# Two layers' attention in one program of 64 slots instead of two programs of 32

**Profile.** One profiled execution on the slowest core, in us unless ns is written; L12 is line 12 of the kernel. 1 busy time (PEld: TensorE's weight loads), 2 busy tenths in 40 slices (PEclk: granted clock), 3 DMA queues, 4 the chain that ended last, 5 costly groups with the idle time before them and its releaser, 6 DMA issues. The chain is left out here.

```text
span 1551.3 us, 21115 instructions
## 1 busy us (share of the span) xinstructions
PE 1335.9 (86%) x7315; PEld 651.9 (42%) x7327; DVE 958.2 (62%) x1649; ACT 850.9 (55%) x1489; POOL 421.0 (27%) x639
## 2 busy tenths in 40 slices
PE   7989874799999999999638999999998799980398
PEld 4545430233434334333314544555544344430287
DVE  5343425688887887883229777776773343997632
ACT  3434330576676777777214655556564444869431
POOL 0000000013443444344623333333232000656300
PEclk9999985899999999999758999999998899995599
DMA  8665647232342433434230143333420000316032
GB/s 276 237 235 202 237 168 175 73 91 64 89 128 75 112 99 97 123 90 125 63 135 2 46 105 102 97 107 104 125 71 29 14 0 0 163 81 244 27 105 85
DMA packets 87914, 170.73 MB, mean 110 GB/s; under 512 B 14585, under 2 KB 49156, under 8 KB 86276
## 3 DMA queue, kind: packets, MB, share of 16 engines
q1 hardware_dynamic: 87812, 169.42, 35.4%
HBM read 108.27 MB, written 60.31 MB: 109 GB/s over the span
## 5 line engine op out<-in xcount | busy, mean ns | idle before, releaser
L1195 DVE TENSOR_REDUCE b_neg_max<-b_score 128x1 f32<-128x512 f32 (+3 forms) x864 | 538.8, 662 | 199.4 <-PE b_score L790 109.4
L1004 ACT ACTIVATE b_probs<-b_exp 128x512 f32<-128x512 f32 (+1 forms) x864 | 462.7, 583 | 297.0 <-PE b_exp L813 296.3
L790 PE MATMUL b_score<-k_stack,q_stack 97*128 97x512 bf16 (+3 forms) x1024 | 360.1, 357 | 47.5 <-issue 20.9
L813 PE MATMUL b_exp<-q_stack,k_stack 100*128 100x512 bf16 (+3 forms) x1024 | 344.9, 344 | 20.0 <-DMA q_stack<-b_max_rows 14.9
L834 PE MATMUL b_av<-b_probs,values 128*17 128x512 f32 (+3 forms) x2048 | 229.5, 520 | 2.9 <-POOL b_probs L1089 1.6
L790 PEld LDWEIGHTS b_score<-k_stack,q_stack 97*128 97x128 bf16 x1024 | 101.1, 99 | 281.5 <-DVE b_neg_max L1195 143.0
L1110 POOL CAST b_max_parts<-b_neg_max 128x16 bf16<-128x16 f32 x64 | 12.6, 196 | 549.8 <-DVE b_neg_max L1195 549.0
L813 PEld LDWEIGHTS b_exp<-q_stack,k_stack 100*128 100x128 bf16 x1024 | 99.9, 99 | 103.3 <-ACT b_probs L1004 27.1
L1089 POOL TENSOR_SCALAR_AFFINE_SELECT b_probs<-b_probs 128x512 f32<-128x512 f32 x96 | 63.1, 657 | 198.1 <-ACT b_probs L1004 197.7
L793 PE MATMUL b_score<-diag_qk,minus_big 128*128 128x128 bf16 x512 | 115.5, 227 | 0.0
L1737 PE MATMUL f_down<-f_w_downT,f_tmp 128*128 128x256 f32 x384 | 85.8, 388 | 4.6 <-DVE f_tmp L1414 4.6
(11 more groups left out here) (209 smaller groups left out, 1779.2 us busy)
## 6 DMA issues: line engine op xcount, KB each, us to landing
q_stack<-s_q SPq DMA_DIRECT2D x384, 64.0 KB
s_k<-a_part_k SPq DMA_DIRECT2D x48, 256.0 KB, 4.4
k_stack<-s_k SPq DMA_DIRECT2D x64, 192.0 KB
s_up<-f_up SPq DMA_DIRECT2D x6, 1536.0 KB, 5.1
s_va<-a_va SPq DMA_DIRECT2D x16, 544.0 KB, 4.0
values<-s_va SPq DMA_DIRECT2D x16, 544.0 KB, 4.1
a_mask_q<-mask_in SPq DMA_DIRECT2D x8, 1024.0 KB, 7.4
k_stack<-s_k SPq DMA_DIRECT2D x64, 128.0 KB
```

Of the source, the lines that this page charges most:

```text
L790: mm = pe.matmul(o, q, KS[half][0:R_MAX, h, 0:w], start=True, stop=not general)
L813: mm = pe.matmul(o, k, QS[half][0:NSTACK, h, q0:T], start=True, stop=not general)
L1004: nc.scalar.activation(probs[kc][:, h0:h0 + m, q0:T], exp_bank[n % RINGS][:, 0:m * w].rearrange("p (h n) -> p h n", h=m), ACT.Exp).then_in ...
L1195: nc.vector.tensor_reduce(neg_max[u][:, qt, h0:h0 + m], score_bank[n % RINGS][:, 0:m * w].rearrange("p (h n) -> p h n", h=m), AX.X, ALU.ma ...
```

**Old kernel.**

| what | value |
|---|---|
| time, median of 3 runs | 1550.6 us (1548.69 to 1552.26) |
| the profiled execution's own time | 1552.98 us |
| its span | 1551.3 us, 21,115 instructions |
| PE busy | 1335.9 us, 86% |
| DVE busy | 958.2 us, 62% |
| ACT busy | 850.9 us, 55% |
| POOL busy | 421.0 us, 27% |
| GpSimd operations of layer 0's after-work, mean | a bias onto x 2.36 us; root 1.04 us with 0.23 us ahead; one of four normalisations 0.55 us; clip 2.79 us; rounding constant 1.04 us; query rest 2.13 us |
| PE, 400 to 712 us, 21 slots | quantised product 6.0 us for 5 batches; a transpose of the normalised x takes 0.158 us of busy time (12.6 us for 80) |

**Computes.**

```python
B, S, D, H = 8, 512, 256, 16
x = x + attention0(_layernorm(x), ctx_1024, ctx_1024, mask)   # masked, with biases
x = x + ternary_ffn(_layernorm(x))     # x_int = clip(round(x / scale), -127, 127); x_int * scale @ w.T + bias
x = x + attention1(_layernorm(x), ctx_1024, ctx_1024)         # causal: keep j < i, and (0, 0)
x = x + gated_ffn(_layernorm(x))       # 4-bit block weights; every activation rounded by its global maximum
# attention: softmax(q k^T / 4) v over 16 heads of 16, then @ W_o + b_o
```

**Change tried.** The two calls become one, whose slots run from -2 to 73. Layer 1's slot 0 is slot 32, so that its first maxima are made in slots 30 and 31, and layer 0's remaining after-work runs in slots 33 to 40. The temporaries of the after-work lie in parts of `normed` and of the turned weights' tensor. The network's weights are loaded in slot 41, quantised in slots 42 to 50, two operations a slot, and turned in slots 46, 48 and 52. Stacks are fetched seven slots ahead in both layers. Layer 1's program stands inside the branch on `general`. On GpSimd the after-work is dealt between the four cuts of a slot.

```diff
-def attention_phase(nc, dram, scratch, const, w, layer, stacks, normed=None, tops=None, ffn=None):
+def attention_phase(nc, dram, scratch, const, w, normed, tops, ffn):
...
-            XB = sb("x_biased", [P, TT, D], F32)
-            XN = sb("xn", [P, TT, D], F32)
-            XN2 = sb("xn2", [P, TT, D], F32)
-            XQT = sb("xqT", [P, DC, T], BF16)
-            X2 = sb("x2", [P, TT, D], F32)
...
-            part = sb("part", [P, PARTS, DC, T], BF16)
...
+        part = ffn.turned_to["down"][:, :, :].rearrange("p f d -> p (f d)").bitcast(BF16).rearrange("p (i c n) -> p i c n", i=PARTS, c=DC)
...
+        XB, XN, XN2, X2 = (room(i, TT) for i in (1, 2, 3, 4))
+        XT, full = (room(i, DC) for i in (5, 6))
+        XQT = normed[:, 7, 0:TT * D // 2].bitcast(BF16).rearrange("p (c n) -> p c n", c=DC)
...
-        LAST = NB * G - 1
-        RING = 2 * G
-        LEAD = RING - 1 if layer == 0 else G
+        LAYER = NB * G
+        LAST = 2 * LAYER - 1
+        RING = 2 * G
+        LEAD = RING - 1
...
+        def behind(t):
+
+            n = t - 1 - G
+            return n // LAYER, n // G % NB, n % G
...
+        QUANTIZE = {42 + n // 2: [m for m in range(18) if m // 2 == n // 2] for n in range(18)}
+        FFN_TURNS = {46: (0, 1, 2), 48: (3, 4, 5), 52: (6, 7, 8)}
+        FFN_LOAD = 41
...
+                if t >= RING - LEAD and there(t + LEAD):
+                    n, g = (t + LEAD) // G, (t + LEAD) % G
+                    sp.wait_ge(exp_full, exponents_through(t + LEAD - RING, TT - 1))
+                    if n >= NB and g == 0:
+                        sp.wait_ge(q_stored, 16 * PARTS * (n - NB + 1))
+                    fetch_stacks(n, g)
...
+                if t == FFN_LOAD:
+                    sp.wait_ge(x_stored[0], 16 * NB)
+                    ffn.load(sp)
...
-                        if layer == 1 and known(t) and t in (2, 3, 4) and s in (3, 8, 13):
-                            ffn.turn(pe, work, 3 * (t - 2) + s // 5)
...
+                        if t in FFN_TURNS and s in (3, 8, 13):
+                            if s == 3:
+                                pe.wait_ge(by_dve[1], ND[1] * (b + 1))
+                            ffn.turn(pe, work, FFN_TURNS[t][s // 5])
...
+                for kc in range(TT):
+                    if there(t) and layer_of(t) == 1:
+                        cut(t, kc)
+                    if l == 1 and j == 1 and kc == 0:
+                        root(1, b)
+                    if l == 0:
+                        after(b, j, kc)
+                    if e is not None:
+                        queries(e, j, kc)
...
-            attention_phase(nc, dram, scratch, const, w, 0, (QS, KS, VA, stack_landed, values_landed))
...
-        attention_phase(nc, dram, scratch, const, kept, 1, (QS, KS, VA, stack_landed, values_landed), normed, kept["tops_x"], weights)
+        attention_phase(nc, dram, scratch, const, w, normed, tops_x, weights)
```

More of the change, by code:

```diff
@@ L540, in attention_phase @@
         work_rows = work[:, :].rearrange("p (t d) -> p t d", t=2)
+        QS, KS = ([sb(f"{n}_stack{i}", [NSTACK, H, T], BF16) for i in range(2)] for n in "qk")
+        VA = two("values", [P, TT, H, VW], F32)
+        DQ = two("dq", [P, TT, T], BF16)
         probs = [sb(f"probs{i}", [P, 4, T], F32) for i in range(TT)]
@@ L557, in attention_phase, with room @@
         less_mean = sb("less_mean", [P, TT], F32)
-        if layer == 0:
-            XB = sb("x_biased", [P, TT, D], F32)
-            XN = sb("xn", [P, TT, D], F32)
-            XN2 = sb("xn2", [P, TT, D], F32)
-            XQT = sb("xqT", [P, DC, T], BF16)
-            X2 = sb("x2", [P, TT, D], F32)
-            XT = sb("xT", [P, DC, T], F32)
-            full = sb("full", [P, DC, T], F32)
-            part = sb("part", [P, PARTS, DC, T], BF16)
[L567 to L572, removed]
+        less_magic = sb("less_magic", [P, 1], F32)
+        part = ffn.turned_to["down"][:, :, :].rearrange("p f d -> p (f d)").bitcast(BF16).rearrange("p (i c n) -> p i c n", i=PARTS, c=DC)
+        def room(i, c):
+            return normed[:, i, :].rearrange("p (c n) -> p c n", c=c)
+        XB, XN, XN2, X2 = (room(i, TT) for i in (1, 2, 3, 4))
+        XT, full = (room(i, DC) for i in (5, 6))
+        XQT = normed[:, 7, 0:TT * D // 2].bitcast(BF16).rearrange("p (c n) -> p c n", c=DC)
+        preset, rows_set = sem("preset"), sem("rows_set")
+        stack_landed = [[sem(f"stack_landed{i}{g}") for g in range(G)] for i in range(2)]
+        values_landed = [sem(f"values_landed{i}") for i in range(2)]
         masks_landed = [sem(f"masks_landed{i}") for i in range(2)]
@@ L575, in attention_phase @@
         exp_full, exp_done = sem("exp_full"), sem("exp_done")
[L576 removed]
+        probs_cut = sem("probs_cut")
         av_done = sem("av_done")
@@ L589, in attention_phase @@
[L589 to L594, removed]
-        NQ = 4
[L596 to L601, removed]
@@ L602, in attention_phase @@
-        EXP_FILLS = [(kc, h, shared[TT - 1 - kc] if causal else 1) for kc in range(TT) for h in range(0, 4, shared[TT - 1 - kc] if causal else 1)]
-        FILLS = len(MAX_FILLS)
-        def fill_of(fills, s):
+        after_full, by_act, by_dve, x_landed, x_stored, ln_stat, ln_var, ln_root, ln_out = (
+            [sem(f"{n}{l}") for l in range(2)] for n in ("after_full", "by_act", "by_dve", "x_landed", "x_stored", "ln_stat", "ln_var", "ln_root", "ln_out"))
+        var_out = sem("var_out")
+        query_full, query_out, x_biased, x2_biased, quantized, q_stored, clipped = (
+            sem(n) for n in ("query_full", "query_out", "x_biased", "x2_biased", "quantized", "q_stored", "clipped"))
@@ new lines, in attention_phase, with there @@
+        rest_out, second_out, third_out = sem("rest_out"), sem("second_out"), sem("third_out")
+        topped = sem("topped")
+        NF = (8, 4)
+        NA = ND = (4, 2)
+        NQ = 4
+        NLN = (2, 1)
+        LAYER = NB * G
+        LAST = 2 * LAYER - 1
+        RING = 2 * G
+        LEAD = RING - 1
+        STEPS = 4 * TT
+        PRESETS = 3
+        ROWS_SET = 16 * 4
+        NLOADS = 10
+        SLOTS = range(-2, LAST + 10)
+        TURN_MAX, TURN_OUT = 5, 10
+        def there(t):
+            return 0 <= t <= LAST
@@ new lines, in layer_of @@
+        def layer_of(t):
+            return t // LAYER
+        widths, MAX_FILLS, EXP_FILLS = [], [], []
+        for layer in range(2):
+            widths.append([P * (n + 1) if layer else T for n in range(TT)])
+            shared = [{P: 4, 2 * P: 2}.get(x, 1) for x in widths[layer]]
+            MAX_FILLS.append([(qt, h, shared[qt]) for qt in range(TT) for h in range(0, 4, shared[qt])])
+            EXP_FILLS.append([(kc, h, shared[TT - 1 - kc]) for kc in range(TT) for h in range(0, 4, shared[TT - 1 - kc])])
@@ L607, in fill_of @@
+        def fill_of(fills, t, s):
+            fills = fills[layer_of(t)]
             n = [f for f, (tile, h, m) in enumerate(fills) if tile == s // 4 and h <= s % 4 < h + m][0]
             return n, s % 4 - fills[n][1], fills[n][2]
[L610 to L618, removed]
-        LAST = NB * G - 1
@@ L620, in attention_phase @@
-        RING = 2 * G
-        LEAD = RING - 1 if layer == 0 else G
[L622 to L630, removed]
-        SLOTS = range(-2, LAST + 10)
-        TURN_MAX, TURN_OUT = 5, 10
-        def run(eng, slot):
-            for t in SLOTS:
-                slot(t, t, 0)
@@ L676, in attention_phase, with does, of_before @@
-        if layer == 1:
-            nc.clear_and_free_semaphores(const["first_sems"])
+            f = sum(tile <= kc for tile, h, m in EXP_FILLS[layer_of(t)]) - 1
+            return exp_fill["exp", t, f] + 1
+        def behind(t):
+            n = t - 1 - G
+            return n // LAYER, n // G % NB, n % G
+        def does(layer, b, t):
+            return behind(t)[0] == layer and 0 <= b < NB
+        def of_before(t):
+            l, b, j = behind(t)
+            n = NB * l + b - 1
+            return n if 0 <= n < NB else None
@@ L717, in slot @@
[L717 to L726, removed]
@@ L749, in _ @@
-            x_source = dram["x"] if layer == 0 else dram["out"]
-            if layer == 0:
-                fetch_stacks(0, 0, 0)
-                for half in range(2):
-                    sp.dma_start(QS[half][R_KEY:R_KEY + 1, :, :], constant_row("one", 1)).then_inc(rows_set, 16)
-                    sp.dma_start(KS[half][R_MAX:NSTACK, :, :], constant_row("one", NSTACK - R_MAX)).then_inc(rows_set, 16)
-                for g in range(1, G):
-                    fetch_stacks(0, 0, g)
-                fetch_values(0, 0)
-                fetch_masks(0, 0)
-                for g in range(G):
-                    fetch_stacks(1, 1, g)
-                fetch_values(1, 1)
-                fetch_masks(1, 1)
-            else:
-                fetch_values(1, 1)
-                ffn.load(sp)
@@ L766, in _ @@
-            sp.wait_ge(preset, PRESETS)
```

(225 more changed lines are left out.)

454 lines of the change are left out of this document (182 added, 272 removed).

**Outcome.** The kernel now needs 3.5% less time.

The changed kernel takes 1495.68 us (median of 4 runs, 1494.0 to 1496.56) against 1550.41 us (4 runs, 1548.69 to 1552.26): a ratio of 0.9646, 95% interval 0.9629 to 0.9662, or 54.7 us less.

The account below looks back on a forecast made before the run. TensorE limits layer 0's steady stretch, but nothing limits the seam, a chain of short operations. Gain 83 less 18 after-work, 8 stalls, 3 weights makes 54 us saved: 1497 us forecast, range 1480 to 1516.

Parts of the forecast that it names:

- The gain at the seam: Between the layers: slot 32 begins near 742 us instead of about 825 us, two full slots replacing the drain; 83 us gained.
- The after-work costs its TensorE time: In layer 1's slots: the last batch's projection, quantised product, transposes and two batches' queries cost PE about 18 us.
- GpSimd's stalls: Beside layer 1's cuts: about 10 us of GpSimd work for the batch in slots of some 11.5 us; 8 us of stalls.
- The weights' load and quantising: In layer 1: the weights' load and VectorE's quantising ahead of maxima reads cost 3 us.
- the turns costing the same as before: In layer 1: turns of weights were inside it before and cost the same, so nothing was counted.
- The other side: Layer 1's 32 slots each lose 3 us to queued loads and late cuts: 96 us lost, about 1580 us; slower: 0.04.

**Why the prediction was right, and which of its terms were not.**

**The main cause.** The merge lets layer 1's first slots run while layer 0's last batch is finished. Each slot has one copy of maxima rows on ScalarE, and these copies are the ruler here. Before, 101.0 us passed between the last copy in layer 0 and the first in layer 1; after, 16.4 us. With nine empty slots put back between the layers, in the same single program, the kernel took 1540.25 us instead of 1495.68 us and this interval was 82.9 us, with the drain as long as before (its last product 70.5 us behind layer 0's last copy, against 70.7 us). So 66.5 of the 84.6 us gained are drain and refill overlapped. Two programs with only the weights' work moved took 1546.69 us, and the interval was 94.8 us: 6.2 us belong to the weights. The 11.9 us between 94.8 and 82.9 are the block's end, for which layer 1 had to wait: with two programs TensorE waited 11.6 us in one piece ahead of layer 1's first scores, and in one program with the gap it did not.

**The gain at the seam.** Predicted as layer 1's first slot 83 us earlier, from two full-length slots in place of the drain. The first copy for layer 1 came 82.8 us earlier, the second 79.6 us. The mechanism of that step was right; counted to the second copy it was 3 us too large, as the two slots took 29.4 us (16.4 and 13.0) where 27 us were reckoned.

**The after-work costs its TensorE time.** Predicted as 18 us, worked out from busy time for the products and transposes in layer 0's steady stretch. Ten slots with it took 127.8 us, against 110.9 us with the gap, which keeps it out of layer 1: 16.9 us, any stalls included. With one of the two partial products left out of each moved product, TensorE's busy time fell by 5.6 us and layer 1 by 4.3 us. TensorE's time is most of the cost; part of the shortfall became a wait for GpSimd, 2.3 us in place of 0.6 us.

**GpSimd's stalls.** Predicted as 8 us on top. This term was mis-sized: 16.9 us hold TensorE's part and the stalls together, and with GpSimd's moved operations cut to 8 of 256 columns the layer took 1.3 us less. TensorE's waits for GpSimd's results add up to 2.7 us from 735 to 865 us: GpSimd's 10 us of work in one slot run mostly while TensorE works on what was already released.

**The weights' load and quantising.** Predicted as 3 us, with the turns costing the same as before. This term was mis-sized too: slots 43 to 53 became 13.9 us longer. With the quantising left out these slots took 127.9 us instead of 138.7 us: 10.8 us of it went and 3.1 us over the kernel before stayed for the turns. VectorE's idle time (busy 36.77 us of 50 before, from 900 to 950 us) did not absorb the operations. An operation of some 1.75 us, as the larger ones are, stands in its order ahead of the reads of the maxima; three score banks are all that TensorE can fill ahead, and its waits for these reads are 9.7 us, and 2.2 us with the quantising left out. The Trainium skill, Perfetto Trace Analysis, section "Tensor Engine Instruction (MATMUL, LD_WEIGHTS)", calls the queues of ScalarE, VectorE and GpSimd strictly first-in, first-out. The trace agrees where it was followed: in slot 44 the read that the program has behind a quantising multiply of 1.75 us at 905.19 us starts at 906.85 us, when the multiply ends.

**What was left out.** The old kernel paid for the same weights' work in its first slots: ten intervals there took 116.7 us against 110.9 us in the kernel with the gap, which has neither that work nor after-work there, so 5.8 us come back. In two programs with only the weights' work moved they took 110.8 us. The prediction said that the turns cost the same in either place, and did not count the quantising that leaves.

**The sum.** Predicted 83 - 18 - 8 - 3 = 54 us. Measured from the copies' second start on: 79.6 - (16.9 - 5.8) - 13.9 = 54.6 us, then nothing to the end of layer 1; the medians differ by 54.7 us. That the total came out to a microsecond is luck: 9 us too much given back for after-work and GpSimd and 6 us of return forgotten met 3 us too much gain at the seam and 11 us too little for the weights. The direction is not luck: the seam's gain is larger than all that was given back.

**The other side.** The way to a slower kernel was loads queued ahead of the maxima's rows and late cuts by GpSimd, at 3 us in each slot of layer 1. It did not come: from slot 54 on the intervals are those of before (105.7 and 105.6 us), with stacks fetched seven slots ahead instead of four.

**The clock.** Between 743 and 796 us of the kernel with the gap the granted clock was 0.65 in the mean, and 1.00 in every stretch of the merged kernel from 740 to 864 us. In the kernel before it was 0.50 from 795 to 803 us, the lower level of 1.2 GHz, with PE busy 0.36 us of the 8, and 0.51 from 803 to 829 us, with PE busy 17.36 us of the 26, so the refill too ran on the lower level. In two programs with the weights' work moved out of the refill it was 0.87 from 803 to 818 us. What the lower level alone cost was not measured. The Trainium skill, TensorE: Matmul & The Clock Gate, section "What's actually happening", names the same two levels and ties them to how busy the array has been; the trace agrees (0.50 at 0.36 us of 8, 1.00 at 9.81 us of 10 in the merged kernel).

**What to carry to other kernels.**

Where one program ends and the next begins, price the seam by a marker that both have once in each slot: the interval from the last of one to the first of the other, less one slot, is about what an overlap can give (86 us by this reckoning here, 84.6 us measured), and the chained work that leaves it cost here about TensorE's busy time for it (16.9 us for 18 us) in the slots that took it in. Work moved onto an engine with idle time is not free when that engine's queue also holds the reads that return another engine's buffers: here about 21 us of VectorE work cost 10.7 us, with VectorE idle a quarter of the time. Of two moves in one change, run each alone before the sum is trusted, since terms that miss in opposite directions hide each other.

**What the runs showed that was not expected.**

- Two limits near each other: with half of the moved products gone the transposes that bring the rounded rows to the quantised product waited 2.3 us instead of 0.6 us for GpSimd, and with GpSimd's moved work nearly gone only 1.3 us came back.
- One VectorE multiply of the gated network took 5.27 us in the profiled run of before, where the two of the same shape ahead of it took 1.22 and 1.23 us. It had started 0.33 us behind GpSimd's multiply, and it ended 1.08 us behind that one's end; the next two, of 2.33 and 2.31 us, also started during a GpSimd multiply and ended 1.09 and 1.08 us behind its end. In the run after the same multiply started 0.04 us ahead of GpSimd's and took 1.23 us. It is about 4 us longer before, and the two profiled spans differ by 57.9 us where the medians differ by 54.7 us. That the order of the starts is the cause was not tried.

The two instructions in the trace of before (start us, us, engine, line):

```profile
1416.06 4.52 POOL L1680 TENSOR_TENSOR f_hidden<-f_hidden,f_tmp 128x2048 int32<-128x2048 int32 x1
...
1416.39 5.27 DVE L1666 TENSOR_TENSOR f_hidden<-f_hidden,f_tmp 128x1024 f32<-128x1024 int32 x1 [1.37 <-ACT f_tmp L1405]
```
